# Holding back the sums of the last 48 units until the last attend is done, and a regrouped final stage, in a two-layer graph kernel

### What is the reference?

```python
x, adj = 8192 x 64 f32, 8192 x 8192 int32 (about 16 ones in a row)
def L0(h, adj, W, a):                        # attention over the neighbours
    Wh = h @ W
    e = leaky_relu((Wh @ a1)[:, None] + (Wh @ a2)[None, :], 0.2)
    attention = softmax(where(adj > 0, e, -9e15), axis=1)
    return elu(attention @ Wh)
def L1(h, adj, U):                           # mean over the neighbours, adj transposed
    deg = adj.sum(axis=0)
    agg = einsum('ji,jd->id', adj, h)
    return relu(agg @ U.T / deg[:, None])
x = x + L0(relu(layernorm(x)), adj, W, a)
x = x + L1(relu(layernorm(x)), adj, U)
```

### What does the change do?

`sums` runs beside `attend` only up to unit 207 (`HELD` is 208). Units 208 to 239 run after the last `attend`, on two pairs of banks in turn (psL for even units, banks 2 and 3 of psA for odd ones). The last strip's `post` is the one of the other strips, on GpSimd, ScalarE and VectorE, with VectorE's parts placed after given adds (`LAST_POST`). An add takes both banks of a unit in one instruction. In the final stage VectorE scales and clips in one instruction, GpSimd adds x1, and the steps L369 and L372 go.

```diff
+HELD = (NS * NC - SLOTS) * UC
+LAST_POST = {7: 2, 13: 5, 16: 6, 18: 7}
...
+        def pair(v):
+            return psA[:, 2:4] if v >= HELD and v % 2 else psL
+
         def sum_bank(v, i):
-            return psA[:, 2 + i] if v >= NU - US and v % 2 == 0 else psL[:, i]
+            return pair(v)[:, i]
...                                                   # GpSimd
-                if s < NS - 1:
+                if s < NS:
                     post(s, k)
...
-                pool.wait_ge(sem("f_rdeg"), f + 1)
-                pool.tensor_scalar(rzero[:, tiles], rdeg[:, tiles], 0.0, 1.0, ALU.mult,
-                                   ALU.mult).then_inc(sem("f_rzero"), 1)
-                pool.wait_ge(sem("f_rzero"), f + 1)
-                pool.tensor_tensor(x1s[:, tiles, :], x1s[:, tiles, :], columns(rzero, tiles.start, tiles.stop, D),
-                                   ALU.add).then_inc(sem("f_x1"), 1)
+                pool.wait_ge(sem("f_mean"), f + 1)
+                pool.tensor_tensor(outs[:, tiles, :], outs[:, tiles, :], x1s[:, tiles, :],
+                                   ALU.add).then_inc(sem("f_out"), 1)
...                                                   # VectorE
             def add(v):
-                for i in range(2):
-                    ct = 2 * GT * (v % US) + GT * i
-                    dve.wait_ge(l2_done, 2 * v + i + 1)
-                    after(dve, added, 2 * (v - US) + i + 1)
-                    dve.tensor_tensor(acc[:, ct:ct + GT, :], acc[:, ct:ct + GT, :],
-                                      psL[:, i, 0:GW].rearrange("p (t w) -> p t w", w=HW),
-                                      ALU.add).then_inc(added, 1)
+                ct = 2 * GT * (v % US)
+                dve.wait_ge(l2_done, 2 * v + 2)
+                after(dve, added, 2 * (v - US) + 2)
+                held = acc[:, ct:ct + 2 * GT, :].rearrange("p (i t) w -> p i (t w)", i=2)
+                dve.tensor_tensor(held, held, pair(v)[:, :, 0:GW], ALU.add).then_inc(added, 2)
...
-                if u > LAG:
+                if LAG < u <= HELD + LAG:
                     add(u - LAG - 1)
...
-            (the last strip's post on VectorE, an add between its steps, and last_add)
+            for w in range(NU - US - HELD):
+                add(HELD + w)
+                if w in LAST_POST:
+                    post(NS - 1, LAST_POST[w])
...
             for f in range(9):
                 if f < 8:
-                    for v in (NU - US + 2 * f, NU - US + 2 * f + 1):
-                        last_add(v)
+                    add(NU - US + 2 * f)
+                    add(NU - US + 2 * f + 1)
...
-                    dve.tensor_tensor(outs[:, tiles, :], psA[:, (f - 1) % 2, :].rearrange("p (t d) -> p t d", t=8),
-                                      columns(rdeg, tiles.start, tiles.stop, D), ALU.mult).then_inc(sem("f_mean"), 1)
-                    need("f_mean", f)
-                    need("f_x1", f)
-                    dve.scalar_tensor_tensor(out=outs[:, tiles, :], in0=outs[:, tiles, :], scalar=0.0,
-                                             in1=x1s[:, tiles, :], op0=ALU.max, op1=ALU.add).then_inc(sem("f_out"), 1)
+                    dve.scalar_tensor_tensor(out=outs[:, tiles, :], in0=psA[:, (f - 1) % 2, :].rearrange("p (t d) -> p t d", t=8),
+                                             scalar=0.0, in1=columns(rdeg, tiles.start, tiles.stop, D),
+                                             op0=ALU.max, op1=ALU.mult).then_inc(sem("f_mean"), 1)
...                                                   # ScalarE
             scaled(NS - 1)
-            need("l_mn")
-            act.activation(p3, p2[:], ACT.Exp).then_inc(sem("l_exp"), 1)
+            for k in range(US - 2, US):
+                post(NS - 2, k)
+            for k in range(8):
+                post(NS - 1, k)
...                                                   # TensorE
-                if v == NU - US:
+                if v == HELD + 1:
                     need("att_ready", 2 * NB)
...
-                before = v - 1 if v <= NU - US else v - 2
+                before = v - 1 if v <= HELD else v - 2
...
-                if u >= LAG:
+                if LAG <= u < HELD + LAG:
                     sums(u - LAG)
...
-            for v in range(NU - LAG, NU - US):
+            for v in range(HELD, NU - US):
                 sums(v)
```

More of the change, by code:

```diff
@@ L119, in build @@
         aggT = over(8 * N + 4096, P, 2, 512)
-        rdeg, rzero = over(9 * N, P, NB), over(9 * N + 256, P, NB)
+        rdeg = over(9 * N, P, NB)
         psT = ctx.enter_context(nc.psum_tensor("psT", [P, 2, 512], F32))
@@ L186, in _ @@
                 sp.dma_start(xb[:], xv[s]).then_inc(sem("xb_landed"), 16)
-                if s < NS - 1:
-                    sp.wait_ge(sem("p_x1"), s + 1)
-                else:
-                    sp.wait_ge(sem("l_x1"), 1)
+                sp.wait_ge(sem("p_x1"), s + 1)
                 sp.dma_start(x1v[s], xb[:]).then_inc(sem("x1_stored"), 16)
@@ L594, in _ @@
                                       ALU.mult).then_inc(sem("i_mean_Wh"), 1)
[L597 to L631, removed]
@@ L632, in _ @@
-            settle()
-            step(dve.tensor_tensor(p1[:], p1[:], over_d(recip), ALU.mult))
-            dve.tensor_scalar(p2[:], p1[:], 0.0, None, ALU.min).then_inc(sem("l_mn"), 1)
-            need("l_mn")
[L636 to L672, removed]
+            for w in range(NU - US - HELD):
+                add(HELD + w)
+                if w in LAST_POST:
+                    post(NS - 1, LAST_POST[w])
@@ L798, in _ @@
                 below(u)
-            need("h2_ready", NS - 1)
-            need("i_alpha")
-            need("i_beta")
             scaled(NS - 1)
-            need("l_mn")
-            act.activation(p3, p2[:], ACT.Exp).then_inc(sem("l_exp"), 1)
+            for k in range(US - 2, US):
+                post(NS - 2, k)
+            for k in range(8):
+                post(NS - 1, k)
             for f in range(8):
```

### Where does the old version spend its time?

One profiled execution on the slowest core, in us unless ns is written; L12 is line 12 of the kernel. 1 busy time (PEld: TensorE's weight loads), 2 busy tenths in 40 slices (PEclk: granted clock), 3 DMA queues, 4 the chain that ended last, 5 costly groups with the idle time before them and its releaser, 6 DMA issues.

```text
span 926.8 us, 33565 instructions
## 1 busy us (share of the span) xinstructions
PE 860.6 (93%) x14668; PEld 851.2 (92%) x14668; DVE 663.8 (72%) x1275; ACT 714.2 (77%) x1243; POOL 284.2 (31%) x551
## 2 busy tenths in 40 slices
PE   6229979999999999999999999999999999999786
PEld 5129979999999999999999999999999999999775
DVE  5963546767777777767777777777776777777788
ACT  4478979888979787888888797878888888978101
POOL 3543042314242322323132423233241314232012
PEclk9659999999999999999999999999999999999999
DMA  7999993889797979698997979796979989830043
GB/s 138 113 234 109 109 115 38 95 88 97 80 96 83 97 80 102 75 102 89 92 100 80 95 82 96 82 103 74 103 81 97 100 83 94 83 39 8 25 98 69
DMA packets 52162, 84.03 MB, mean 91 GB/s; under 512 B 10480, under 2 KB 18736, under 8 KB 51760
## 3 DMA queue, kind: packets, MB, share of 16 engines
q0 software_dynamic: 33792, 67.11, 74.1%
q1 hardware_dynamic: 17024, 13.73, 5.1%
q10 hardware_dynamic: 1200, 1.05, 0.4%
HBM read 278.99 MB, written 4.23 MB: 306 GB/s over the span
## 4 chain that ended last, share of the span: by engine, by line
PE 85%; DVE 7%; issue 4%; ACT 1%; POOL 1%; DMA 0%; DVEq 0%; POOLq 0%; ACTq 0%
PE psA L904 48%; PE psL L926 23%; PE psT L885 12%; DVE sums L670 1%; PE psL L871 1%; DVE adj_ring L557 1%; DVE sums L515 1%; ACT below L761 1%; DVE adj_ring L452 0%; PE psA L851 0%; DMA adj_ring<-x 0%; DVE adj_ring L689 0%; DVE adj_ring L555 0%; PE psT L834 0%; POOL adj_ring L208 0%
## 5 line engine op out<-in xcount | busy, mean ns | idle before, releaser
L761 ACT ACTIVATE below<-s_rows,t_column 128x512 int8<-128x512 f32 x1024 | 634.4, 717 | 6.8 <-DVE masks L502 6.8
L904 PE MATMUL psA<-V,masks 128*128 128x130 f16 x8192 | 509.0, 221 | 33.4 <-DVE masks L506 33.3
L904 PEld LDWEIGHTS psA<-V,masks 128*128 128x128 fp8e4 x8192 | 476.9, 98 | 35.1 <-issue 28.5
L515 DVE TENSOR_TENSOR sums<-sums,psL 128x258 f32<-128x258 f32 x480 | 202.8, 424 | 180.4 <-PE psL L926 173.5
L926 PE MATMUL psL<-h,adj_ring 128*128 128x129 f16 x3968 | 266.6, 221 | 7.7 <-DVE sums L515 7.4
L926 PEld LDWEIGHTS psL<-h,adj_ring 128*128 128x128 fp8e4 x3968 | 236.1, 98 | 9.7 <-DVE sums L515 9.6
L502 DVE TENSOR_TENSOR masks<-psT,below 128x1024 uint16<-128x1024 uint16 x256 | 177.1, 692 | 47.4 <-PE psT L885 22.4
L506 DVE TENSOR_TENSOR masks<-psT,masks 128x1024 uint16<-128x1024 uint16 x256 | 177.1, 692 | 8.7
L885 PE MATMUL psT<-ident,adj_ring 128*128 128x128 bf16 x2048 | 157.3, 220 | 0.0
L208 POOL DMA_DIRECT2D adj_ring<-adj x64 | 50.1, 784 | 314.9 <-PE psL L926 267.5
L885 PEld LDWEIGHTS psT<-ident,adj_ring 128*128 128x128 bf16 x2048 | 126.0, 98 | 0.2
(11 more groups left out here) (154 smaller groups left out, 382.0 us busy)
## 6 DMA issues: line engine op xcount, KB each, us to landing
adj_ring<-adj POOLq DMA_DIRECT2D x64, 1024.0 KB, 14.4
s_rows<-s_dram SPq DMA_DIRECT2D x2, 1536.0 KB, 21.6
xb<-x SPq DMA_DIRECT2D x16, 128.0 KB, 7.9
x_dram<-xb SPq DMA_DIRECT2D x16, 128.0 KB, 2.0
out<-adj_ring SPq DMA_DIRECT2D x8, 256.0 KB, 2.6
adj_ring<-x SPq DMA_DIRECT2D x2, 512.0 KB, 5.9
adj_ring<-x ACTq DMA_DIRECT2D x2, 512.0 KB, 6.4
s_rows<-s_dram SPq DMA_DIRECT2D x1, 768.0 KB, 12.5
```

What stands on the lines that cost most here:

```text
L515: dve.tensor_tensor(acc[:, ct:ct + GT, :], acc[:, ct:ct + GT, :], psL[:, i, 0:GW].rearrange("p (t w) -> p t w", w=HW), ALU.add).then_inc(a ...
L761: last = act.activation(G[:, u % GB, q, :, l], srow[:, rows], ACT.Sign, bias=tcol[:, tile:tile + 1])
L904: last = pe.matmul(psA[:, b, VW * k:VW * k + VW], mask[:, q, b * P:b * P + P, l], V[:, tile, VP * k:VP * k + VW], start=(c == 0 and q == 0 ...
```

### How long did it take before?

| what | value |
|---|---|
| median of 3 runs | 929.62 us |
| profiled execution: its own time, its span | 928.94 us, 926.8 us |
| PE, PEld busy | 860.6 us (93%), 851.2 us (92%) |
| ScalarE (ACT), VectorE (DVE) busy | 714.2 us (77%), 663.8 us (72%) |
| GpSimd (POOL) busy | 284.2 us (31%) |
| 100 to 800 us: PE, ACT, DVE busy | 694.82, 594.89, 502.23 us of 700 |
| 854 to 886 us: PE, DVE, POOL busy, granted clock | 24.40, 24.44, 0.00 us of 32, 0.95 |
| final stage: start of L681 to start of the next L681 | 4.20 us in six steps of seven, 2.80 us in the first |

### What happened to the run time?

Run time went down by 0.86%.

The kernel after takes 921.52 us, the median of four runs (920.93 to 922.49), against 929.69 us for the kernel before, run beside it: a ratio of 0.9914 with a 95% interval of 0.9896 to 0.9933. It is 8.2 us faster; forecast were 919.5 us in a range of 914 to 925.

The account below looks back on a forecast made before the run. The prediction took TensorE as the limit up to the last attend, then TensorE waiting on VectorE's last post, and VectorE as limit in the final stage; 13 - 8 + 5 = 10 us gained gave 919.5 us, between 914 and 925.

Parts of the forecast that it names:

- the 1.36 us as VectorE's own: Final stage: L693 with its 1.36 us leaves VectorE, which falls below TensorE's 3.2 us a step, from 4.2.
- The 20 attends without sums end 13 us earlier, paced by ScalarE at 2.47 us a unit.: Last 20 attends: TensorE needs 2.26 us a unit, ScalarE 2.47; 50 us against 63, so 13 us earlier.
- 32 held units take 31 us, 8 more than before.: Behind the last attend: 29.1 us at TensorE's pace, 31 with VectorE's post steps eating the slack; 8 us more.
- The GpSimd post needs 24 us and hides.: Behind the last attend: the last strip's post on GpSimd needs about 24 us, hidden behind the 32 units of sums.
- The final stage gains 5.2 us.: Final stage: seven shorter steps save 5.6 us, the add on GpSimd costs 0.4 at the end; summed as 5.
- Merged adds change nothing earlier, since masks come with over 1 us to spare, and a held unit's add of about 0.7 us leaves some tenths of slack.: Before the held part merging costs nothing; in it, two pairs of banks leave a 0.7 us add some tenths of slack.
- The way to the other side, pairs that don't overlap, 1.7 us a unit.: Held part: sums and add in turn, about 1.7 us a unit, 54 in all, giving 943 us; chance of slower 0.05.

### Why the forecast of 10 us was right in kind and 2 us too high

The kernel became 8.2 us faster, 929.69 to 921.52 us, for two reasons: the final stage's steps became shorter (about 4.7 us) and TensorE now works on held sums while the last strip's post runs (about 3.7 us). The first was taken back by itself in a run of its own, the second in part, by holding 14 units instead of 32.

**The final stage's add of x1 was slow because of its neighbour.** With the old final stage put back into the new kernel the time was 926.18 us, so this piece is worth 4.7 us, some 0.5 of which was a lower TensorE clock in the last step of that run. Before, the clip with the x1 add took 1.36 us on VectorE in every step but the last, where it took 0.69 and nothing ran on GpSimd; a step took 4.20 us on VectorE where TensorE needed 3.20. In the 1.36 us an instruction of 1.04 us ran on GpSimd which, like VectorE's, reads two operands from SBUF. From the timeline of the kernel before, a middle step (the first two lines) and the last step's end:

```profile
907.69 1.04 POOL L372 TENSOR_TENSOR adj_ring<-adj_ring 128x512 f32<-128x512 f32 x1
907.91 1.36 DVE L693 SCALAR_TENSOR_TENSOR adj_ring<-adj_ring 128x512 f32<-128x512 f32 x1
...
923.13 0.69 DVE L693 SCALAR_TENSOR_TENSOR adj_ring<-adj_ring 128x512 f32<-128x512 f32 x1
```

The Trainium skill, page "SBUF — State Buffer", section "Who interferes with whom", says that a VectorE instruction with two SBUF inputs contends with a GpSimd instruction that reads SBUF, and that the order of issue decides which of the two is blocked. The traces agree: VectorE's, begun 0.22 us behind GpSimd's, takes 1.36 us, and 0.69 without it. With the add left on VectorE and GpSimd idle it took 0.69 us, a step 3.40 us, and the kernel 921.67 us, the same as the change within its interval. The forecast took the 1.36 us as VectorE's own and credited their move to GpSimd. The size was right (a step of 3.2 us, TensorE's own, as forecast), the reason half wrong: the gain lay in ending the overlap, and the move itself was not needed for it.

**Held sums hide the last post.** The rest, 3.7 us (929.91 to 926.18), comes from the attends and the part behind them. Before, VectorE did the last strip's post alone, between its adds, and of the 23.00 us from the last attend to the final stage TensorE was busy for 15.11. Now the post runs on GpSimd, 25.4 us long, and TensorE works on held sums for 31.15 of 31.43 us. With only 14 units held TensorE stood still for 9.34 us before the final stage and the kernel took 925.83 us, 4.3 more than with 32 held; the final stage, which began at a lower TensorE clock behind the wait, is 1.97 us longer in it. With 26 held, just as long as the post, it took 919.87 us. Moving the post to GpSimd without sums to cover it gains nothing: with 14 held this part took 23.10 us. Whether the post could have stayed on VectorE with 32 units held, and whether one pair of banks would have done instead of two, was not tried. Holding is no gain in itself: a held unit costs about 0.98 us behind the attends and gives back 11.95 / 20 = 0.60 us on average in them. It pays as far as it covers the post, and the last six units held cost 1.05 us more than they gave by the traces; the intervals of the two kernels' times overlap.

The terms of the forecast, one by one:

- *The 20 attends without sums end 13 us earlier, paced by ScalarE at 2.47 us a unit.* Right in mechanism, 1 us too large: 11.95 us. ScalarE's pace was 2.46 us over eight units. Just before them ScalarE stood still for 1.00 us, waiting for GpSimd's square in strip 14's post; that this is the missing microsecond was not shown. With one of ScalarE's four mask instructions left out in the last 18 units the attends took 46.42 instead of 50.93 us and the kernel 916.85 us, so ScalarE is why 20 x 0.91 = 18.2 us of sums taken out gave only 12: 4.5 of the 6.2 us that are missing are its own. The Trainium skill, page "ScalarE: Activation LUTs", section "What ACT_TABLE_LOAD costs", gives an instruction with a pointer bias (N + 335) / 1.2 ns and an overlap of about 93 ns back to back, an estimate of 613 ns for 512 elements; the trace agrees, with 0.616 us.
- *32 held units take 31 us, 8 more than before.* Measured: 31.43, 8.43 more. The size was right by luck: the forecast put the 2 us above TensorE's 29.1 down to VectorE's post steps. Nearly all of it was the merged add: with one add per bank and the post steps in the same places the part took 29.26 us.
- *The GpSimd post needs 24 us and hides.* 25.4 us, and it hides.
- *The final stage gains 5.2 us.* 4.22. The seven steps gained 5.25 us as against 5.6; the stage began 0.36 us later, because the first step waits for a merged add where it waited for half of one; and its end is 0.67 us longer instead of 0.4, since GpSimd takes 1.26 us for the add that VectorE did in 0.69.
- *Merged adds change nothing earlier, since masks come with over 1 us to spare, and a held unit's add of about 0.7 us leaves some tenths of slack.* The first half holds: from 100 to 800 us TensorE is as busy as before (693.88 and 694.82 us). The second half is the step that failed: the forecast gave the merging no price where VectorE's adds hold TensorE up. Behind the attends VectorE and TensorE hand two pairs of banks to and fro, and a merged add of 0.69 us begins only when both banks are full and frees both only at its end; two adds recorded with 0.42 us each, begun 0.45 us apart, free the first bank while the second is filled. With one add per bank the kernel took 918.15 us, 3.4 us less, of which the trace shows 2.17 in the held part and 1.13 in the final stage.
- *The way to the other side, pairs that don't overlap, 1.7 us a unit.* It didn't happen: 0.98 us a unit on average.

So the two parts of the change that pay are the held sums and a VectorE add in the final stage that GpSimd no longer slows; the merged adds gave back more than a quarter of what the rest brings (11.6 us without them).

### What carries over to other kernels?

When two engines hand a few banks to and fro, the time until a bank comes free counts, not the work of the engine that empties it: fewer and larger instructions can be slower although their engine is less busy (here 2.17 us slower with 4.25 us less work for VectorE). Work moved behind the end of a loop paid here as long as it covered a chain that would have left the engine idle, and not beyond; count it by the chain's length. And when one instruction takes twice as long in all steps but the last, look for what runs beside it before moving it.

### What did the runs show of the hardware that was not expected?

- VectorE's instruction with two SBUF operands of 128 x 512 f32: 0.69 us alone, 1.36 us with a two-operand GpSimd instruction of 1.04 us begun 0.2 us earlier.
- GpSimd's add of 128 x 512 f32 took 1.04 us with one operand a broadcast column and 1.26 us with two full operands, also at the very end, where VectorE was idle.
- VectorE's adds from PSUM, one behind the other without a wait: 128 x 258 started 0.34 us apart (each recorded as 0.42), 128 x 516 started 0.6 us apart (recorded as 0.69). Packed like this, merging saves some 0.07 us of VectorE's time per unit.
- After a wait of 9.34 us TensorE's first 16 products took 1.92 us instead of 1.07, at a granted clock of 0.50 (the 1.2 GHz level). The kernel before had such a stretch too, 882.90 to 886.00 us at 0.56, behind a stretch, 866.00 to 883.00 us, in which TensorE was busy for 9.40 of 17 us; the kernel after had none between its attends and its final stage (1.00).
